# A table of numbers sets the order of the look-ahead work in two attention stages, and two copies per head become DMA transfers

## The chip, the cores and the metric

The kernel runs on the 8 cores of one Trainium2 chip. The cores are independent: cores 2b and 2b+1 both work on batch b, compute the first layer and the attention of the second layer for all of its 1024 tokens, and split only the last part (each owns 512 tokens). A time is the device time in microseconds of the slowest core for one execution of the whole program. The kernel before takes 1445.39 us (median of three, 1443.9 to 1445.74).

## The reference, cut to what matters

Two layers, each with two parts, on activations of 4 batches x 1024 tokens x 128 channels. Every part is `x = x + gate * part(layernorm(x) * (1 + scale) + shift)`:

```
layer 0, part 1: a selective scan (32 heads)
layer 0, part 2 ("moe"): 8 heads of 64, causal attention with gated expert values
    sel = argmax(sigmoid(x @ w_gate)) over 8 experts, per token and head; gm = onehot(sel) * gate
    values = einsum('bhne,ehdk,bnd->bhnk', gm, value_experts, x)
    attn = softmax(causal(q*scale @ k.T));  out = attn @ values
    out = einsum('bhne,ehkd,bhnk->bhnd', gm, output_experts, out), summed over heads
layer 1, part 1 ("att"): 16 heads of 64, causal attention, plain values  V = x @ P_v
layer 1, part 2: a small attention (16 heads of 8) and a top-2 mixture of 8 experts
```

The change lies in the two parts with 64-wide heads, "moe" and "att". The value of a token in the moe part is a product with all 8 experts (512 columns), multiplied by the one-hot gate, and summed over the experts.

## The kernel before, in words

Heads go in pairs (h = 0, 1): moe has 4 rounds r of one pair, att has 8. The tokens are 8 blocks of 128 (NT = 8). For a head, a round needs:

- **qk**: keys and queries, 128 rows x 1024 tokens in two PSUM banks, each of 3 matmuls (a product in three parts, high and low halves). ACT copies the halves of each bank to KA and QA (`ka`, `qa`), DVE writes the remainders to the other half of KA and to QB (`kl`, `ql`).
- **twice**: ACT copies QA's rows 0 to 63 into its rows 64 to 127; **dup**: ACT copies KA's rows 0 to 63 to KB. Every tile below reads the first, every score the second.
- **tiles** x{h}{i}{f}: 12 matmuls per head of query block i with key half f, whose row maxima DVE takes from PSUM (`tensor_reduce`, L1674) into `mcol`; after the last one DVE merges two columns (**M**), PE transposes the maxima (**last**), and DVE writes them as eight extra rows of QB (**R**), so that scores come out with their maximum subtracted.
- **V**: values. In moe V{c}{h} is one block of 128 tokens: 3 matmuls of 512 columns, a DVE product with the gate (L1683), and a sum over experts, by DVE for even c (L1643), by POOL for odd c (three adds). In att V is one bank per head, 8 matmuls of 64 columns (L1344), copied by ACT.
- **scores** in 16 slots u = 2j + h: s{u} on PE (keys of block j against all queries from it on; L1367, L1368), then an exp on ACT (e{u}, L1528), then an add into `acc` on POOL (a{u}, L1601); **weighted** p{j} on PE (L1384) follows in slot 2j + 3. At the end ACT copies the output from PSUM (`o`), PE sums `acc` over partitions (**tail**, L1395), ACT makes the reciprocal (ln, exp), and DVE multiplies (`n`, L1692); all that from "tail" on stands in the next round's slots 1 to 3.

Everything but scores, weighted and tail is **look-ahead**: while round r runs, its slots hold the qk, tiles and V of round r + 1. `plan(moe)` says in which slot and in which of its three parts (before the scores, after them, after weighted): head 0's qk in slot 0, its tiles and V in slots 3 to 7, head 1's qk in slot 8, the rest in 9 to 15. What round 0 needs is computed before it in an **opening** (`first_plan`: the steps of both heads in turn), and the last round has no look-ahead. Each engine issues its own steps in the program's order and waits on counters: `m_pe`, `m_dve`, `m_act`, `v_pool` for look-ahead steps, `s_*` and `t_*` for scores and tails. Within slot u ACT issues the exp first, then the look-ahead steps of the slot, sorted by kind.

The scores use PSUM banks 2 to 5, the output 0 and 1. Look-ahead steps of head 0 take banks 6 and 7 in turn, those of head 1 banks 6, 7, 2, 4 (2 and 4 are free from slot 8 on, when no score reaches the first half of the queries). In the opening head 0 takes banks 0 and 1, head 1 banks 3 and 5. The weights of round r + 2 are split into high and low parts by ACT in slot 6 and by POOL in slot 8 (`round_weights`, `rest_of_weights`).

## Time and profile before

| | |
|---|---|
| median of three | 1445.39 us |
| profiled execution | 1442.35 us, its span 1440.6 us |
| moe opening, first qk to first exp | 478.8 to 538.3 us |
| moe rounds 0, 1, 2 (first exp to first exp) | 56.0, 55.5, 58.0 us |
| moe round 3 (last) | 25.1 us |
| att opening, first qk to first exp | 843.1 to 870.6 us |
| att rounds 0 to 6 | 290.3 us in all |
| att round 7 (last) | 25.1 us |

A round is told by its first exp (L1528, 128x1024), since ACT does it soon after the round's first scores. PE is busy for 85% of the span, DVE for 61%. A busy PE in the profile has modelled ends: two matmuls on each other's heels overlap in it, and one that runs at half clock is as busy as one at full clock.

### The profile page before, as it was taken

The numbers are of one execution on the slowest core, as the hardware profiler recorded it, in microseconds if no ns is written. First come the engines' busy times: TensorE is split into PE (matmuls) and PEld (weight loads), VectorE is DVE, ScalarE is ACT, GpSimd is POOL, SyncE is SP. The second block draws the span as 40 slices with busy tenths as digits, with TensorE's granted clock in tenths as the row PEclk, the third lists the DMA queues.
The fourth block names the chain that finished last, engine by engine and source line by source line (L and its number), as shares of the span: only waits on it lengthen the run. The fifth ranks groups of instructions, "written<-read, shape, count | busy, mean of one in ns | idle before, by whom it ended". The sixth has DMA issues, their size and how long they took to land.

```text
span 1440.6 us, 20879 instructions; the slowest of 8 cores (1431.8 to 1440.6 us)
## 1 busy us (share of the span) xinstructions
PE 1221.7 (85%) x6136; PEld 703.4 (49%) x6136; DVE 879.0 (61%) x1334; ACT 665.7 (46%) x889; POOL 613.9 (43%) x509
## 2 busy tenths in 40 slices
PE   5779999999997468888889978999999987788867
PEld 2567776767664344544533345555555543122223
DVE  4877878778883776776524464555555523677322
ACT  4347475666653414334410044455555542267723
POOL 8645555565552437666530005555455572000000
PEclk8668899999999699899979988899999998689969
DMA  5000000000000100100000000000000001000000
GB/s 162 13 2 2 3 2 4 2 4 3 3 3 7 32 19 1 48 1 1 1 1 30 11 15 7 6 7 7 7 7 1 1 22 51 0 1 1 1 1 7
DMA packets 8747, 17.80 MB, mean 12 GB/s; under 512 B 3200, under 2 KB 5120, under 8 KB 8096
## 3 DMA queue, kind: packets, MB, share of 16 engines
q1 hardware_dynamic: 8640, 16.47, 3.9%
q8 instruction: 55, 0.90, 0.3%
q14 instruction: 52, 0.43, 0.1%
HBM read 15.81 MB, written 0.66 MB: 11 GB/s over the span
## 4 chain that ended last, share of the span: by engine, by line
PE 62%; DVE 14%; issue 12%; ACT 11%; DVEq 0%; DMA 0%; ACTq 0%; POOL 0%; POOLq 0%
PE PS L1384 7%; PE PS L1349 5%; PE PS L1441 4%; PE PS L1367 4%; PE PS L1368 3%; PE PS L723 3%; PE PS L644 2%; PE PS L1894 2%; PE PS L646 2%; PE PS L645 2%; DVE arena L1674 2%; PE PS L1916 2%; PE PS L1395 2%; PE PS L760 2%; PE PS L1880 2%
## 5 line engine op out<-in xcount | busy, mean ns | idle before, releaser
L1601 POOL TENSOR_TENSOR arena<-arena 128x896 f32<-128x896 f32 (+6 forms) x168 | 215.3, 1296 | 112.3 <-ACT arena L1528 111.6
L1528 ACT ACTIVATE arena<-PS 128x1024 f32<-128x1024 f32 (+3 forms) x192 | 124.8, 650 | 275.5 <-PE PS L1368 149.8
L1674 DVE TENSOR_REDUCE arena<-PS 128x1 f32<-128x512 f32 (+3 forms) x288 | 150.2, 551 | 115.8 <-PE PS L1352 102.6
L1349 PE MATMUL PS<-KA,QA 128*128 128x512 f32 (+3 forms) x288 | 114.8, 433 | 49.4 <-DVE arena L1674 20.1
L1367 PE MATMUL PS<-QA,KA 128*128 128x512 f32 (+3 forms) x288 | 120.8, 420 | 7.4 <-DVE QB L1637 5.3
L1384 PE MATMUL PS<-arena 128*64 128x512 f32 (+3 forms) x576 | 119.6, 530 | 1.5 <-ACT arena L1528 1.5
L1349 PEld LDWEIGHTS PS<-KA,QA 128*128 128x128 f32 x288 | 59.2, 210 | 106.7 <-issue 103.2
L1597 POOL TENSOR_TENSOR arena<-arena,one_col 128x1024 f32<-128x1024 f32 x24 | 45.0, 1894 | 148.2 <-ACT arena L1528 86.7
L1368 PE MATMUL PS<-QB,KB 72*128 72x512 f32 (+3 forms) x288 | 103.7, 361 | 0.0
L2029 DVE TENSOR_REDUCE arena<-PS 128x1 f32<-128x512 f32 x128 | 82.5, 685 | 27.5 <-PE PS L1894 26.8
L1843 POOL TENSOR_TENSOR arena<-arena 128x512 f32<-128x512 f32 x4 | 5.1, 1272 | 171.9 <-ACT arena L1965 171.9
L1075 DVE TENSOR_TENSOR arena<-PS,arena 128x512 f32<-128x512 f32 x64 | 44.1, 689 | 55.7 <-PE PS L723 45.0
L723 PE MATMUL PS<-arena 128*128 128x256 f32 x256 | 73.9, 414 | 4.6 <-ACT arena L908 2.5
L1984 ACT ACTIVATE arena<-PS 128x1024 f32<-128x1024 f32 x64 | 64.4, 1024 | 26.9 <-PE PS L1905 26.8
L1367 PEld LDWEIGHTS PS<-QA,KA 128*128 128x128 f32 x288 | 59.6, 207 | 30.1 <-issue 27.8
L898 ACT ACTIVATE arena<-PS 128x512 f32<-128x512 f32 x64 | 38.2, 596 | 74.8 <-PE PS L711 64.8
L1717 DVE TENSOR_TENSOR arena<-arena,PS 128x1024 f32<-128x1024 f32 x36 | 43.6, 1221 | 46.0 <-PE PS L1430 38.0
L1441 PE MATMUL PS<-arena 128*128 128x512 f32 x128 | 65.2, 634 | 4.2 <-DVE arena L1717 4.2
L1692 DVE TENSOR_TENSOR arena<-arena 128x1024 f32<-128x1024 f32 x12 | 25.2, 2101 | 62.9 <-ACT arena L1513 62.9
L1894 PE MATMUL PS<-arena,scan_w 64*128 64x512 bf16 x128 | 47.5, 429 | 17.7 <-DVE arena L2029 17.5
L1087 DVE SCALAR_TENSOR_TENSOR arena<-arena,PS 64x64 f32<-64x64 f32 x192 | 53.8, 280 | 13.0 <-PE PS L735 1.8
L556 POOL TENSOR_TENSOR arena<-arena 128x1024 f32<-128x1024 f32 x16 | 38.0, 2372 | 52.7 <-DVE arena L1054 52.7
(346 smaller groups left out, 2897.3 us busy)
## 6 DMA issues: line engine op xcount, KB each, us to landing
scan_w<-in_proj SPq DMA_DIRECT2D x3, 1024.0 KB, 13.6
arena<-in_moe_v SPq DMA_DIRECT2D x4, 512.0 KB, 5.5
arena<-in_moe_out SPq DMA_DIRECT2D x4, 512.0 KB, 5.3
scan_w<-in_ffn_experts SPq DMA_DIRECT2D x1, 2048.0 KB, 11.1
scan_w<-in_scan_out SPq DMA_DIRECT2D x1, 1024.0 KB, 18.8
arena<-in_att_qk SPq DMA_DIRECT2D x8, 128.0 KB, 2.1
arena<-in_mod SPq DMA_DIRECT2D x1, 768.0 KB, 7.6
xT<-in_x SPq DMA_DIRECT2D x1, 512.0 KB, 4.9
```

The source lines that it names most:

```text
L723: last = mm(bank(5)[:, 2 * P * k:2 * P * k + 2 * P], Bro[par][:, P * c:P * c + P], Cblk[:, c].rearrange("n h t -> n (h t)"), start=True, s ...
L1349: last = mm(B[:, 0:k1 - k0], QA[:, par, h, P * i:P * i + P], KA[:, par, h, k0:k1], start=True, stop=not diag, skip_group_check=True)
L1367: mm(o, KA[:, par, h, P * j:P * j + P], QA[:, par, h, q0:q1], start=True, stop=False, skip_group_check=True)
L1368: last = mm(o, KB[0:KR, par, h, P * j:P * j + P], QB[0:KR, par, h, q0:q1], start=False, stop=not diag, skip_group_check=True)
L1384: last = mm(bank(i)[64 * h:64 * h + 64, q0 - HALF * i:q1 - HALF * i], V1[:, par, j, h, :], Pq[:, j % 2, h, q0:q1], start=(j == 0), stop=(j ...
L1441: last = mm(bank(i), wo_e[:, r % 2, e, :], v2(masked[:, e % 2, :])[i], start=(n == 2), stop=(n == NOUT), skip_group_check=True)
L1528: act.activation(Pq[:, j % 2, h, P * j:T], bank(2 + 2 * h, 2)[:, P * j:T], ACT.Exp).then_inc(*S.s_act.step(f"e{u}"))
L1601: pool.tensor_tensor(acc[:, h, P * j:T], acc[:, h, P * j:T], Pq[:, j % 2, h, P * j:T], ALU.add).then_inc(*S.s_pool.step(f"a{u}"))
L1674: dve.tensor_reduce(dst, B[:, 0:n], AX.X, ALU.max).then_inc(*S.m_dve.step(name))
L1894: mm(bank(6 + h), Qs[g][a][row, P * i:P * i + P], v2(Ks[g][a])[f][row], start=True, stop=True, tile_position=(64 * h, 0)).then_inc(*fm_pe. ...
L1984: act.activation(P4[:, k % 2, 2 * a:2 * a + 2].rearrange("p a t -> p (a t)"), bank(2 + 2 * a, 2), ACT.Exp).then_inc(*fa_act.step(f"e{u}"))
L2029: dve.tensor_reduce(mhalf[:, 2 * a + h, f, i:i + 1], bank(6 + h), AX.X, ALU.max).then_inc(*fm_dve.step(f"x{a}{n}{h}"))
```

## The change

The rules of `plan` and `first_plan` are replaced by two tables of text, `SLOTS` and `OPENING`, one for moe and one for att. A token is a step and its head; the bar parts the three places of a slot; a step that ends in "-" is of the running round itself ("late"), all others are of the next. Six values of moe are late: V60, V21, V20, V30, V40 in slots 1 to 4 and V61 in slot 7. Banks are given in turn by age to every step (`bank_turns`), not by head. In moe rounds both heads' qk stand in slot 0; in att head 0's stands in slot 0 and head 1's in slot 4. The opening of moe puts V01 first and the transposes of the gates ("turn0") behind V11, ahead of every tile. Besides:

- twice and dup are `dma_start` on ACT's queue, 64 rows x 4 KB each; tiles wait for `qd_dma`, scores for `kb_dma`.
- V of att is one bank per four blocks and both heads: 4 matmuls of 128 columns (L1344 was 8 of 64), twice per round.
- The gates are read in place; the packed copy `gmp` is gone.
- M stands behind the last tile of its head, `last` waits for its bank too; `weighted` waits for the values of its own block.
- The weights of round r + 2 are split in slots 12 (ACT) and 13 (POOL), and SP loads them once all values of round r are computed.
- In the last round of each part the adds of odd slots are DVE's, not POOL's.

```diff
+        SLOTS = {
+            True: (
+                " |  | qk1 qk0 twice0",
+                " | V10 V00 x010 twice1 | x020 V60-",
...
+        OPENING = {
+            True: (
+                "V01 qk1 qk0 dup1 V00 V11 turn0 x100 x110 x000 x030 x010 V10 x150 x041 x120 "
...
+                at = min(banks, key=lambda b: -2 if p >= 0 and b in (2, 4) and holder.get(b, (None, -1))[1] != p else age[b])
...
+                                take((what, h, r, f), p, (6, 7, 2, 4) if u >= NT and what != "last" else (6, 7))
...
                     if what == "qk":
-                        if h:
-                            pe.wait_ge(*S.s_act.upto("e7", r - 1))
...
+                        pe.wait_ge(S.dma[r % 2], (r // 2 + 1) * 32)
+                        pe.wait_ge(*S.w_pool.upto("lo", r))
+                        pe.wait_ge(*S.h_dve.upto("h1"))
                         for f in range(2):
...
+                            bank_free(what, h, r, f)
...
-                if item == (0, 0):
+                if item == OPENS[moe][h, r]:
                     pe.wait_ge(*S.m_dve.upto(f"ql{h}1", r))
-                    pe.wait_ge(*S.m_act.upto(f"qd{h}", r))
+                    pe.wait_ge(S.qd_dma[h], 16 * (r + 1))
...
-                        for c in range(NT):
-                            last = mm(B[:, HD * c:HD * c + HD], hT[:, P * c:P * c + P], wv[:, par, h, 0], start=True, stop=True)
+                        pe.wait_ge(S.dma[par], (r // 2 + 1) * 32)
+                        for c in range(4 * h, 4 * h + 4):
+                            last = mm(B[:, P * (c - 4 * h):P * (c - 4 * h) + P].rearrange("t (h k) -> t h k", h=2),
+                                      hT[:, P * c:P * c + P], wv[:, par, :, 0], start=True, stop=True)
...
-                        pe.wait_ge(*S.m_act.upto(f"kb{g}" if r == 0 else "kb1", r))
+                        pe.wait_ge(S.kb_dma[g], 16 * (r + 1))
...
                     elif what == "twice":
                         act.wait_ge(*S.m_act.upto(f"qa{h}1", r))
-                        act.activation(QA[HD:P, par, h], QA[0:HD, par, h], ACT.Copy).then_inc(*S.m_act.step(f"qd{h}"))
+                        act.dma_start(QA[HD:P, par, h].bitcast(F32), QA[0:HD, par, h].bitcast(F32)).then_inc(S.qd_dma[h], 16)
                     elif what == "dup":
-                        act.activation(KB[0:HD, par, h], KA[0:HD, par, h], ACT.Copy).then_inc(*S.m_act.step(f"kb{h}"))
+                        act.wait_ge(*S.m_act.upto(f"ka{h}1", r))
+                        act.dma_start(KB[0:HD, par, h].bitcast(F32), KA[0:HD, par, h].bitcast(F32)).then_inc(S.kb_dma[h], 16)
...
-                    if u == 6 and p + 2 < S.n:
+                    if u == 12 and p + 2 < S.n:
                         round_weights(act, S, p + 2)
...
+                    if h == 0 or r < S.n - 1:
+                        add(u, j, h, r)
+                    maxima(steps_in(moe, p, u))
+                    if u == 13 and p + 2 < S.n:
                         rest_of_weights(pool, S, p + 2)
...
-                dve.tensor_copy(gmp, pair_gates(p)).then_inc(*S.gmp.step("gmp"))
...
+                    if u % 2 and r == S.n - 1:
+                        add(u, u // 2, r)
+                    maxima(steps_in(moe, p, u))
                     if u == 3 and behind:
                         tail(*behind)
```

PE at the start of moe round 1, before: from the second part of head 0's qk in slot 0 to the tail in slot 1 (L644 to L646 qk, L1367 to L1371 scores, L1395 tail).

```order
L644 MATMUL PS<-h_hi,wqk_hi 128x512
L645 MATMUL PS<-h_lo,wqk_hi 128x512
L646 MATMUL PS<-h_hi,wqk_lo 128x512
L1367 MATMUL PS<-QA,KA 128x512
L1368 MATMUL PS<-QB,KB 128x512
L1371 MATMUL PS<-mask_kq,identb 128x128
L1367 MATMUL PS<-QA,KA 128x512
L1368 MATMUL PS<-QB,KB 128x512
L1395 MATMUL PS<-arena,ones_f 64x512 x4
```

And now, from slot 1's scores to the first tile (L1486 to L1490 scores, L643 to L645 with wv two values, L1465 the tile; its mask and the tail follow); the 12 matmuls of both heads' qk, 6 before, stand ahead of these.

```order
L1486 MATMUL PS<-QA,KA 128x512
L1487 MATMUL PS<-QB,KB 128x512
L1490 MATMUL PS<-mask_kq,identb 128x128
L1486 MATMUL PS<-QA,KA 128x512
L1487 MATMUL PS<-QB,KB 128x512
L643 MATMUL PS<-wv_hi,h_hi 128x512
L644 MATMUL PS<-wv_lo,h_hi 128x512
L645 MATMUL PS<-wv_hi,h_lo 128x512
L643 MATMUL PS<-wv_hi,h_hi 128x512
L644 MATMUL PS<-wv_lo,h_hi 128x512
L645 MATMUL PS<-wv_hi,h_lo 128x512
L1465 MATMUL PS<-KA,QA 128x256
```

Two values and the first tile of head 0, which reads the doubled queries, have moved in front of the tail.

ACT in the moe opening, before: from the last copy of qk to the first exp (L1500 twice, L1757 the turned gates, L1502 dup, L1528 exp).

```order
L1492 ACTIVATE QA<-PS 64x512
L1500 ACTIVATE QA<-QA 64x1024 [waits mom_act] x2
L1757 ACTIVATE arena<-PS 64x512 [waits gt_pe]
L1757 ACTIVATE arena<-PS 64x512
L1757 ACTIVATE arena<-PS 8x512 x2
L1502 ACTIVATE KB<-KA 64x1024 x2
L1528 ACTIVATE arena<-PS 128x1024 [waits mos_pe,mos_pool,mov_pool]
```

And now (L1638 dup, L1910 the turned gates, L1635 twice, L1664 exp):

```order
L1627 ACTIVATE QA<-PS 64x512
L1638 DMA KB<-KA 64x1024 [waits mom_act]
L1910 ACTIVATE arena<-PS 64x512 [waits gt_pe]
L1910 ACTIVATE arena<-PS 64x512
L1910 ACTIVATE arena<-PS 8x512 x2
L1635 DMA QA<-QA 64x1024 [waits mom_act]
L1638 DMA KB<-KA 64x1024 [waits mom_act]
L1635 DMA QA<-QA 64x1024 [waits mom_act]
L1664 ACTIVATE arena<-PS 128x1024 [waits mos_pe,mos_pool,mov_pool,mom_dve]
```

Both heads' twice, a DMA now, has moved behind the turned gates.

PE in slots 2 and 3 of att round 0, before (L1344 the value of a head), and below it the whole of slot 3's look-ahead now with the weighted step between (L1465 tiles, L1519 weighted):

```order
L1367 MATMUL PS<-QA,KA 128x512
L1368 MATMUL PS<-QB,KB 128x512
L1344 MATMUL PS<-arena,hT 128x64 x8
L1367 MATMUL PS<-QA,KA 128x384
L1368 MATMUL PS<-QB,KB 128x384
```

```order
L1465 MATMUL PS<-KA,QA 128x512
L1465 MATMUL PS<-KA,QA 128x256
L1468 MATMUL PS<-mask_qk,identb 128x128
L1519 MATMUL PS<-arena 64x512 x4
L1465 MATMUL PS<-KA,QA 128x128
L1468 MATMUL PS<-mask_qk,identb 128x128
L1486 MATMUL PS<-QA,KA 128x256
```

Tiles begin a slot earlier, and the values have left this place: they stand in slots 1 and 9, with four matmuls each.

## Rows read from the trace of the kernel before

**Rows 1.** Busy us of each engine, share of the span, instructions.

```profile
PE 1221.7 (85%) x6136; PEld 703.4 (49%) x6136; DVE 879.0 (61%) x1334; ACT 665.7 (46%) x889; POOL 613.9 (43%) x509
```

**Rows 2.** Busy time by stretch: length, PE, PEld, DVE, ACT, POOL, granted clock, DMA.

```profile
538.30:594.30 56.00, 47.01 (x215) 28.80 (x214) 38.71 (x61) 21.33 (x31) 36.31 (x42) 0.93 0.03 8
594.30:649.80 55.50, 46.89 (x224) 28.07 (x223) 41.16 (x62) 23.17 (x34) 37.15 (x42) 0.96 0.08 24
649.80:707.80 58.00, 48.75 (x224) 28.33 (x222) 40.99 (x61) 21.86 (x32) 34.20 (x40) 0.94 0.00 1
707.80:732.90 25.10, 21.85 (x115) 10.41 (x114) 1.66 (x1) 13.26 (x19) 21.96 (x16) 0.97 0.00 1
...
995.90:1037.50 41.60, 37.94 (x208) 22.40 (x207) 22.96 (x37) 23.11 (x34) 22.32 (x17) 0.96 0.02 5
```

**Rows 3.** Timeline of moe round 1: start, us, instruction, idle before, releaser.

```profile
605.31 2.61 DVE L1692 TENSOR_TENSOR arena<-arena 128x1024 f32<-128x1024 f32 x1
608.53 0.76 PE L1349 MATMUL PS<-KA,QA 128*128 128x512 f32 x1 [1.79 <-DVE arena L1674]
627.96 0.47 PE L644 MATMUL PS<-wv_hi,h_hi 128*128 128x512 f32 x1 [1.47 <-DVE QB L1637]
631.01 0.30 PE L1349 MATMUL PS<-KA,QA 128*128 128x128 f32 x1 [1.57 <-ACT QA L1500]
647.31 0.27 PE L1318 MATMUL PS<-ident,arena 128*8 128x128 f32 x1 [2.27 <-DVE arena L1634]
```

**Rows 4.** Timeline of att rounds 1 and 3.

```profile
917.04 1.90 PE L1344 MATMUL PS<-arena,hT 128*128 128x64 f32 x16
...
1009.75 0.47 PE L1349 MATMUL PS<-KA,QA 128*128 128x512 f32 x1 [1.94 <-DVE arena L1674]
```

**Rows 5.** Stretch behind that wait in att round 3, columns as above.

```profile
1011.20:1014.60 3.40, 3.40 (x9) 0.96 (x9) 0.98 (x2) 1.75 (x2) 1.81 (x1) 0.50 0.00 0
```

**Rows 6.** A 128-column f32 product in the scan, timeline.

```profile
205.82 1.05 PE L735 MATMUL PS<-arena 128*128 128x128 f32 x8
```

**Rows 7.** Groups of moe round 1 on DVE and ACT: count, busy, mean ns, idle before.

```profile
L1683 DVE TENSOR_TENSOR arena<-PS,arena 128x512 f32<-128x512 f32 x16 | 10.9, 682 | 4.0 <-PE PS L646 4.0
L1643 DVE TENSOR_REDUCE arena<-arena 128x64 f32<-128x512 f32 x8 | 8.5, 1063 | 0.2
L1674 DVE TENSOR_REDUCE arena<-PS 128x1 f32<-128x512 f32 x12 | 8.1, 681 | 3.6 <-PE PS L1352 1.8 <-PE PS L1349 1.7
...
L1491 ACT ACTIVATE KA<-PS 64x512 fp32r<-64x512 f32 x4 | 2.4, 594 | 0.1
...
L1500 ACT ACTIVATE QA<-QA 64x1024 fp32r<-64x1024 f32 x2 | 2.1, 1057 | 0.1
```

**Rows 8.** DMA issues by line: count, KB each, median us from issue to landing.

```profile
arena<-in_moe_v SPq DMA_DIRECT2D x4, 512.0 KB, 5.5
...
arena<-in_ffn_out SPq DMA_DIRECT2D x1, 256.0 KB, 3.2
out<-x_own SPq DMA_DIRECT2D x1, 256.0 KB, 2.1
```

**Rows 9.** Timeline of the moe opening.

```profile
488.90 2.19 DVE L1784 TENSOR_TENSOR arena<-arena 128x512 f32<-128x512 f32 x1
495.35 0.44 PE L1349 MATMUL PS<-KA,QA 128*128 128x128 f32 x1 [10.62 <-DVE QB L1660]
500.27 3.10 PE L1745 MATMUL PS<-ident,arena 128*64 128x128 f32 x16
505.30 2.17 ACT L1757 ACTIVATE arena<-PS 64x512 bf16<-64x512 f32 x4 [17.82 <-PE PS L1748]
538.27 1.03 ACT L1528 ACTIVATE arena<-PS 128x1024 f32<-128x1024 f32 x1 [28.76 <-PE PS L1368]
```

**Rows 10.** Timeline of the last moe round.

```profile
724.71 0.49 ACT L1528 ACTIVATE arena<-PS 128x384 f32<-128x384 f32 x1 [0.91 <-POOL arena L1601]
739.08 1.23 DVE L1692 TENSOR_TENSOR arena<-arena 128x1024 f32<-128x1024 f32 x1 [23.56 <-ACT arena L1513]
```

433 lines of the change are left out of this document (271 added, 162 removed), and 2 rows, old and new, of the table OPENING.

## The prediction

> **What bounds the kernel now.** The profiled execution took 1442.35 us, its span 1440.6. I read the busy shares first: PE is busy for 85% of it [rows 1]. Then the stretches. The change touches only the moe and att parts: 59.5 us of moe opening, moe rounds of 56.0, 55.5 and 58.0 us, a last one of 25.1, 27.5 us of att opening, seven att rounds that make 290.3 us, and a last one of 25.1 [rows 2]. Everything else should keep its time.
>
> What a round must cost on PE can be read from the last round, which has only scores, weighted and tail and is nearly gapless at its start. A steady moe round adds 16 values, 24 tiles and two qk. Its row has PE busy for 46.9 of 55.5 us and DVE for 41.2; the att row has PE busy for 37.9 of 41.6 and DVE for 23.0 [rows 2]. So moe rounds wait in both directions between PE and DVE, and att rounds are PE's.
>
> The timeline tells where PE waits. In moe round 1 four waits stand out: 1.79 us for a row maximum, 1.47 for the R step of head 0, 1.57 for ACT's doubling of the queries, 2.27 for the M step at the round's end, 7.1 us in all [rows 3]. The first has its cause in the row above it: DVE's multiplication `n` took 2.61 us in the middle of head 0's tiles, while PE had filled both banks. In att rounds the same `n` costs PE 1.94 us [rows 4], and right behind it PE got half its clock (1.2 GHz) for 3.4 us [rows 5], which costs another 1.7 us. In att the rows of rounds 2 to 6 read alike, 41.1 to 41.6 us with a granted clock of 0.96, as the one shown [rows 2].
>
> **Att rounds.** (1) Values: the two heads' value steps are 8 matmuls each of 64 columns, 16 records and 1.90 us per head [rows 4]. Now there are 4 matmuls of 128 columns per step. Eight records of a 128-column product took 1.05 us in the scan [rows 6], so the width costs nothing visible and a step costs 1.05: 2 x 0.85 = 1.7 us less. (2) The wait behind `n`: in the table head 0's tiles around slot 3 are few, and behind `n` comes head 1's qk, which PE can do without DVE; the 1.94 us go, and with them the 1.7 us at half clock. (3) At the round's end `last` of head 1 has the weighted step p6 ahead of it and only p7 behind, and the 1.57 us that moe's first tile of head 1 waits for ACT has its like in att (about 1 us); head 1's twice stands three slots ahead of its first tile now. I take 1 us for both. What comes new: x030, in slot 2, waits for the doubled queries. From the round's start, PE needs 1.0 us for s0 and 1.4 for qk; ACT does e0 until 2.3 and four copies of 0.59 [rows 7] until 4.7, issues, and with 3.0 us of landing (below) PE may go at 7.7, where it would be at 7.2: 0.5 us. And six steps stand in a row in slot 9, at 0.2 to 0.9 us on PE and 0.3 to 0.7 on DVE; I allow 1.6 us there and for small latencies. Sum: 1.7 + 1.94 + 1.7 + 1.0 - 0.5 - 1.6 = 4.2 us per round, seven rounds: **-29.4**. Bounds: only the values' 1.7 (-11.9), and 5.7 without the allowance (-40).
>
> **Moe rounds.** Here I walked one round slot by slot with the durations of rows 3 and 7. The start is worse than before: PE does s0 until 1.0 and two banks of qk until 2.5, then stops, as the other two need banks 6 and 7 back. ACT copies from 2.3 on, 0.6 us each, DVE follows with 0.69 each, and PE ends qk at 6.5 instead of 3.9 without waits. DVE ends its splits at 8.6. s1 and two values bring PE to 9.3; x010 wants head 0's doubled queries, which ACT issues at 7.8 and which land at 10.7 or so. Idle on PE: about 5 us, all in slots 0 and 1, and behind it the tail, 6 us later than now, which holds POOL's first add. POOL has 36 to 37 us of work in a round [rows 2]; it starts at 13 and ends at 50, so it just fits. What follows has two bounds. On DVE, the row's 41.2 us less 5.5 of splits and 1.2 of an R are 34.5, so the round can't end before 8.6 + 34.5 = 43.1, and with some 3 us in which DVE waits, 46. On PE, 55.5 less the 7.1 of waits and 2.2 lost to the clock (0.96) are 46.2, some of which are small waits that may stay; with the 5 us above it is 51.2. I take 50.5 us per round, nearer to PE's bound, since the idle start may bring a stretch of half clock, worth 1.7: 151.5 us against 56.0 + 55.5 + 58.0 = 169.5, so **-18.0**. The four waits of now are gone in this walk, since `last` stands in slots 11 and 15 with work around it. Bounds: nothing gained (0), and 46 us (-31).
>
> **Moe opening.** The gates end on DVE at 491.1 and the first tile runs at 495.35 now; the turn starts at 500.27, its copies on ACT end at 507.5, and DVE is all but full until the first exp at 538.27 [rows 9]. Changed: V01, then 8 splits of 0.7, V00 and V11 fill DVE until 501.4; the turn can start at 499.7, its copies end near 507, and only then ACT issues twice. First tile at 510, 15 us later than now, with DVE idle for 9 us. Against that DVE loses six products (4.1), five sums (5.3) and the gates' copy (0.9), which go into the running rounds. What DVE has left from 510.6 on: 24 maxima, 8.1 us for the wide ones [rows 7] and 5.0 for the narrower, seven products at 0.68, one sum, two R at 1.2 and two M, 22 us; e0 waits for V41's sum, the last of them: 510.6 + 22 + 1.9 of small waits = 534.5. **-3.8**, between +2 and -8.
>
> **Att opening.** Both twice are issued behind the eight copies, where ACT did the first in 1.06 us [rows 7]; the landing takes 3.0, the values no longer fill PE meanwhile, and DVE, which sets the pace behind it, starts later: **+1.2**.
>
> **Last rounds.** Five late values stand in moe's slots 1 to 4, where PE has no gap, 0.7 us each, and the sixth in slot 7: +4.2. Both last rounds lose exps that wait for POOL's add, 0.91 us in the row, the second of five such waits that make some 3 us [rows 10]; I put half of it on the path: -1.5 each. So **+2.7** and **-1.5**. DVE's adds read two SBUF operands, as `n` does, and `n` took 1.23 us alone [rows 10] and 2.61 beside a POOL add [rows 3]. The Trainium skill (SBUF — State Buffer, "SBUF: two separate sides") says that such a DVE instruction and a GpSimd one shut each other out for their whole length; the trace agrees. By it the adds of two engines would still run one after the other and the -1.5 would fall to zero in both rounds, 3 us more in the sum.
>
> **The DMA copies.** No SBUF-to-SBUF transfer is in the trace. 256 KB took 2.1 and 3.2 us to land, and 512 KB 5.5 [rows 8]; I take 3.0 for these 256 KB, between 2.1 and 5.5. ACT gets back 4 x 1.06 us a round less four issues, but ACT is busy for 23.1 of 41.6 us [rows 2], so this is worth nothing by itself. What counts is the wait at twelve places: ten round starts (head 0's first tile) and two openings, each at about 1 us per us of landing. Both ends: -11 at 2.1, +30 at 5.5. The dups are read half a round later, and cost nothing. A page speaks against this edit: the Trainium skill (SBUF — State Buffer, "Door 1: The DMA port swizzle") has 64 partitions reach 8 of 16 ports, some 218 GB/s, with about 2 us fixed; by it a copy takes 3.2 us, against ACT's 1.06 us in the trace, and the sum would be 2 us higher.
>
> **Sum.** -29.4 - 18.0 - 3.8 + 1.2 + 2.7 - 1.5 = -48.8 us. 1442.35 - 48.8 = 1393.6; the median of before is 3.0 us above its profiled execution, so **1397 us**.
>
> **Rivals.** (A) Att rounds gain only the narrower values: another wait takes the place of that for `n`, for instance DVE in slot 9, and brings the half clock with it. For it speaks that each gap near 2 us had it behind it. -11.9 in place of -29.4: 1414. (B) Moe rounds gain nothing: the stop in slots 0 and 1 is longer than walked, as everything (copies, splits, DMA, tail, POOL's adds) hangs on one chain there, and POOL, which has 37 us to do behind it, ends too late: 1397 + 18 = 1415. (C) Copies land as late as the 512 KB loads, 5.5 us: 1427. (D) Slower: the landing takes so long that it eats the gain. Place: x010 in moe and x030 in att, at each round's start; price 12 us per us; it decides from 3.0 + 48.8 / 12 = 7.1 us on. With 8 us the time is 1457. Against it: nothing of this size in the trace lands so late. (E) The table closes what I allowed for: no new gap in att (-1.6 x 7), no half clock in moe (-1.7 x 3): 1381. (F) The gains are all given back by waits between engines that the walk does not see, and the time stays: 1445.
>
> **How the numbers follow.** Forecast 0.43, A 0.17, B 0.13, C 0.07, D 0.04, E 0.14, F 0.02. The forecast's own range is 1388 to 1406. With A, B, E and C it reaches from 1379 to 1429; D, F and the tails are outside. This kernel's measurement tells about 0.2% (3 us) from no change: faster 0.93, same 0.02, slower 0.05.
>
> **What would show it.** Right: att rounds of 37 us from first exp to first exp, without a wait of 2 us in slots 4 to 6; moe rounds of 50 to 51 us with PE idle for some 5 us in slots 0 and 1 and DVE busy for over 38; first moe tile near 510 us; a twice landing in about 3 us. Wrong: landings of over 5 us, moe rounds over 54 us, att rounds over 40 us, exps in slots 8 to 15 waiting for POOL, or half clock more often than now.

## The result, and the profile after

| | before | after |
|---|---|---|
| time, us (median, lowest to highest) | 1444.7 (1443.9 to 1445.74) | 1376.79 (1375.77 to 1427.13) |
| ratio, 95% interval | | 0.9527 [0.9508, 0.9546] |
| profiled execution, us | 1442.35 | 1376.5 |

The changed kernel is 4.7% faster. The forecast was 1397 us and its range began at 1379, so the time lies 20 us under the forecast and 2 us outside the range. (The highest time is of a run in which one die was disturbed; such runs are left out of the ratios, and of the time of e10 below.)

The stretches of the profile after, with the same columns as [rows 2]: length, PE, PEld, DVE, ACT, POOL, granted clock, DMA share, GB/s. In order: moe opening from the end of the gates, the three running moe rounds, the last one, the first att round, a later one, and the last one up to its last exp.

```profile
486.70:530.60 43.90, 26.04 (x106) 18.61 (x106) 29.34 (x50) 2.19 (x5) 11.42 (x22) 0.68 0.09 19
530.60:580.00 49.40, 43.68 (x210) 26.14 (x208) 39.21 (x60) 17.28 (x28) 34.12 (x38) 0.97 0.15 36
580.00:630.20 50.20, 45.44 (x223) 26.68 (x223) 40.90 (x61) 19.32 (x30) 37.13 (x44) 1.00 0.19 56
630.20:681.30 51.10, 46.90 (x223) 26.99 (x224) 40.62 (x61) 18.11 (x27) 35.60 (x44) 0.97 0.10 22
681.30:707.30 26.00, 25.79 (x129) 13.39 (x129) 19.70 (x19) 12.14 (x18) 13.47 (x12) 1.00 0.00 1
848.00:884.00 36.00, 33.62 (x184) 19.89 (x183) 21.57 (x36) 17.21 (x29) 22.02 (x17) 0.98 0.15 34
955.20:991.20 36.00, 34.57 (x192) 19.74 (x191) 23.27 (x37) 19.09 (x31) 21.98 (x17) 1.00 0.16 36
...
1097.60:1118.90 21.30, 21.30 (x111) 10.18 (x111) 11.13 (x8) 12.25 (x18) 10.76 (x8) 1.00 0.01 0
```

Against [rows 2] two things stand out. The att row went from 41.6 to 36.0 us: PE is busy 3.4 us less, idle 2.2 us less, and the granted clock went from 0.96 to 1.00. It is 1.00 in every att round but the first (0.98). And the moe rounds went from 55.5 to 50.2 us with DVE as busy as before.

What is left of waiting in that att round, from PE's timeline (start, us, instruction, idle before it, releaser):

```profile
962.15 0.47 PE L1465 MATMUL PS<-KA,QA 128*128 128x512 f32 x1 [0.80 <-DMA QA<-QA]
```

That is x030 waiting for the doubled queries of its head. The other two gaps of this round are 0.38 and 0.25 us, ahead of the two `last`. No gap stands in slot 9.

The start of moe round 1, the same view:

```profile
583.38 0.47 PE L643 MATMUL PS<-h_hi,wqk_hi 128*128 128x512 f32 x1 [1.65 <-DVE QB L1796]
...
584.82 0.47 PE L643 MATMUL PS<-h_hi,wqk_hi 128*128 128x512 f32 x1 [0.50 <-DVE QB L1796]
...
588.44 0.47 PE L643 MATMUL PS<-wv_hi,h_hi 128*128 128x512 f32 x1 [0.85 <-DVE QB L1796]
...
590.15 0.35 PE L1465 MATMUL PS<-KA,QA 128*128 128x256 f32 x1 [0.77 <-DMA QA<-QA]
```

Three waits for DVE's splits and one for the transfer, 3.8 us in slots 0 and 1, and behind them only one of 0.4 us. The 7.1 us of [rows 3] are gone. In all PE is idle for 4.8 us of this round (8.6 before) and busy for 45.4 (46.9), at a granted clock of 1.00 (0.96).

The transfers (KB each, median us from issue to landing):

```profile
KB<-KA ACTq DMA_DIRECT2D x24, 256.0 KB, 2.9
QA<-QA ACTq DMA_DIRECT2D x24, 256.0 KB, 2.9
```

**Sum of the parts**, from profiled execution to profiled execution (65.9 us):

| part | forecast | measured |
|---|---|---|
| up to the first exp | -3.8 | -7.7 (slowest cores); -4.6 (median of eight cores) |
| three moe rounds | -18.0 | -18.7 (169.5 to 150.8) |
| last moe round and att opening | +2.7 + 1.2 | +3.8 (162.9 to 166.7) |
| seven att rounds | -29.4 | -40.7 (290.3 to 249.6) |
| last att round and all behind it | -1.5 | -2.6 (279.7 to 277.1) |

So 11.3 of the 17.1 us missed lie in the att rounds and 3.9 ahead of the first exp. The forecast's other 3.0 us are those that I added for the median of before over its profiled execution; after, the median is only 0.3 above it.

### The profile page after: what moved, and what is told of

The parts are those of the page before. It is cut to its first block, busy times and chain, and to the rows that moved or that the text cites. A ratio compares the mean times of both kernels' runs of the same rounds, so it can differ in the third digit from the quotient of the medians.

```text
span 1374.7 us, 20947 instructions; the slowest of 8 cores (1371.4 to 1374.7 us)
## 1 busy us (share of the span) xinstructions
PE 1163.2 (85%) x5969; PEld 661.8 (48%) x6008; DVE 899.9 (65%) x1346; ACT 617.4 (45%) x841; POOL 591.7 (43%) x493
## 4 chain that ended last, share of the span: by engine, by line
PE 57%; DVE 14%; ACT 14%; issue 11%; DMA 3%; DVEq 0%; ACTq 0%; POOLq 0%
PE PS L1519 7%; PE PS L1574 5%; PE PS L1465 4%; PE PS L1486 4%; PE PS L1487 3%; DMA QA<-QA 2%; DVE arena L1809 2%; PE PS L2047 2%; PE PS L643 2%; PE PS L2069 2%; PE PS L722 2%; DVE arena L2182 2%; PE PS L2033 2%; PE PS L645 2%; PE PS L644 2%
## 5 line engine op out<-in xcount | busy, mean ns | idle before, releaser
L1664 ACT ACTIVATE arena<-PS 128x1024 f32<-128x1024 f32 (+3 forms) x192 | 124.6, 650 | 241.8 <-PE PS L1490 108.4
L1744 POOL TENSOR_TENSOR arena<-arena 128x896 f32<-128x896 f32 (+6 forms) x154 | 196.0, 1288 | 68.9 <-ACT arena L1664 68.4
L1486 PE MATMUL PS<-QA,KA 128*128 128x512 f32 (+3 forms) x288 | 118.8, 413 | 2.5 <-DVE QB L1777 2.4
L1465 PE MATMUL PS<-KA,QA 128*128 128x512 f32 (+3 forms) x288 | 102.0, 407 | 15.6 <-DMA QA<-QA 14.2
L1519 PE MATMUL PS<-arena 128*64 128x512 f32 (+3 forms) x576 | 114.1, 502 | 0.7 <-issue 0.5
L1740 POOL TENSOR_TENSOR arena<-arena,one_col 128x1024 f32<-128x1024 f32 x22 | 41.3, 1893 | 155.0 <-ACT arena L1664 88.9
L1487 PE MATMUL PS<-QB,KB 72*128 72x512 f32 (+3 forms) x288 | 100.6, 350 | 0.0
L2182 DVE TENSOR_REDUCE arena<-PS 128x1 f32<-128x512 f32 x128 | 82.6, 686 | 27.2 <-PE PS L2047 26.3
L1465 PEld LDWEIGHTS PS<-KA,QA 128*128 128x128 f32 x288 | 54.6, 198 | 66.5 <-issue 62.8
L722 PE MATMUL PS<-arena 128*128 128x256 f32 x256 | 70.5, 398 | 7.1 <-ACT arena L907 4.1
L1867 DVE TENSOR_TENSOR arena<-arena,PS 128x1024 f32<-128x1024 f32 x36 | 43.6, 1221 | 46.8 <-PE PS L1563 38.9
L1486 PEld LDWEIGHTS PS<-QA,KA 128*128 128x128 f32 x288 | 57.5, 200 | 24.7 <-issue 22.8
L1487 PEld LDWEIGHTS PS<-QB,KB 72*128 72x128 f32 x288 | 55.7, 194 | 2.3
## 6 DMA issues: line engine op xcount, KB each, us to landing
scan_w<-in_scan_out SPq DMA_DIRECT2D x1, 1024.0 KB, 18.9
```

Source lines behind the costliest of these rows:

```text
L722: last = mm(bank(5)[:, 2 * P * k:2 * P * k + 2 * P], Bro[par][:, P * c:P * c + P], Cblk[:, c].rearrange("n h t -> n (h t)"), start=True, s ...
L1465: last = mm(B[:, 0:k1 - k0], QA[:, par, h, P * i:P * i + P], KA[:, par, h, k0:k1], start=True, stop=not diag, skip_group_check=True)
L1486: mm(o, KA[:, par, h, P * j:P * j + P], QA[:, par, h, q0:q1], start=True, stop=False, skip_group_check=True)
L1487: last = mm(o, KB[0:KR, par, h, P * j:P * j + P], QB[0:KR, par, h, q0:q1], start=False, stop=not diag, skip_group_check=True)
L1519: last = mm(bank(i)[64 * h:64 * h + 64, q0 - HALF * i:q1 - HALF * i], V1[:, par, j, h, :], Pq[:, j % 2, h, q0:q1], start=(j == 0), stop=(j ...
L1664: act.activation(Pq[:, j % 2, h, P * j:T], bank(2 + 2 * h, 2)[:, P * j:T], ACT.Exp).then_inc(*S.s_act.step(f"e{u}"))
```

## Experiments

All times by stretch, in us, read from each kernel's trace as the median of its eight cores: the start of the first exp; the three running moe rounds (the medians of the three added up); from the last moe round's first exp to att's first exp; the median running att round; and from the last att round's first exp to the end (most of it a stage that no edit touches).

| kernel | time | ratio to before, 95% | first exp | 3 moe rounds | to att | att round | rest |
|---|---|---|---|---|---|---|---|
| before | 1444.7 | | 533.9 | 169.7 | 162.8 | 41.3 | 279.7 |
| after | 1376.8 | 0.953 [0.951, 0.955] | 529.2 | 151.0 | 165.8 | 35.6 | 277.9 |
| e1 | 1436.2 | 0.995 [0.992, 0.997] | 533.2 | 170.8 | 162.7 | 41.0 | 278.3 |
| e2 | 1456.4 | 1.007 [1.005, 1.010] | 538.4 | 169.5 | 162.8 | 42.5 | 277.4 |
| e3 | 1376.9 | 0.954 [0.949, 0.958] | 530.0 | 149.5 | 164.9 | 35.2 | 274.0 |
| e4 | 1367.0 | 0.948 [0.944, 0.952] | 528.3 | 147.8 | 164.0 | 35.4 | 275.7 |
| e5 | 1432.2 | 0.986 [0.983, 0.990] | 535.7 | 169.1 | 162.7 | 37.7 | 288.3 |
| e6 | 1401.7 | 0.965 [0.962, 0.969] | 531.2 | 150.4 | 169.6 | 36.7 | 284.5 |
| e7 | 1377.0 | 0.951 [0.945, 0.957] | 529.0 | 146.8 | 164.3 | 35.4 | 280.2 |
| e8 | 1376.0 | 0.949 [0.945, 0.952] | 522.6 | 150.1 | 166.0 | 35.6 | 279.7 |
| e9 | 1391.1 | 0.961 [0.958, 0.964] | 529.8 | 151.0 | 165.0 | 35.6 | 289.5 |
| e10 | 1470.8 | 1.018 [1.015, 1.021] | 533.5 | 178.6 | 163.4 | 44.3 | 284.0 |
| e11 | 1367.1 | 0.946 [0.945, 0.948] | 522.9 | 147.5 | 164.3 | 35.0 | 275.5 |
| e12 | 1377.1 | 0.953 [0.950, 0.956] | 530.4 | 150.6 | 164.8 | 35.6 | 274.6 |
| e13 | 1377.4 | 0.954 [0.949, 0.958] | 529.1 | 150.4 | 165.1 | 35.8 | 275.0 |
| e14 | 1358.2 | 0.940 [0.937, 0.943] | 522.2 | 147.8 | 161.3 | 35.0 | 275.7 |

The last column varies by 15 us between kernels that are nearly equal there, and the experiments ran on four chips. So the verdicts below go by the stretch that an edit touches, and by the time only where it agrees.

**e1: n away from head 0's tiles, in the kernel before.**

```diff
-                    if u == 3 and behind:
+                    if u == (3 if moe else 8) and behind:
                         tail(*behind)
```

> The kernel before, with one thing moved: in the att rounds DVE's multiplication n stands behind slot 8 (behind the splits of head 1) and not behind slot 3; the moe rounds are as before. My theory is that n in the middle of head 0's tiles costs each of the seven running att rounds 1.94 us of waiting and 1.7 us of half clock behind it. Then a round goes from 41.3 to about 37.7 us, and the time from 1444.7 to about 1419. Rival 1, the half clock has another cause and only the wait goes: 39.4 us per round, 1431. Rival 2, in the order of before another wait takes its place (head 1's first tiles wait for DVE then): 41 us per round, 1443 to 1445.

Measured: rounds of 41.0 us, and in one or two late rounds 37.9 to 38.2. Windows of core 1, att rounds 2 and 6 (columns as in [rows 2]):

```profile
947.50:988.50 41.00, 39.34 (x208) 23.47 (x207) 22.05 (x37) 23.12 (x35) 22.14 (x17) 0.92 0.02 6
1112.00:1149.90 37.90, 36.24 (x208) 21.87 (x206) 21.70 (x37) 22.81 (x33) 21.47 (x16) 1.00 0.00 1
```

The wait behind n is gone in both: PE's idle time is 1.7 us, where the row of before has 3.7. But in the first of them 6.8 us of the round run at half clock (1.2 GHz), twice as long as before. It begins behind a wait of 0.82 us of head 1's first tile for ACT's doubled queries; and the same wait, in the same place, stands in the round that kept its full clock:

```profile
974.47 0.30 PE L1349 MATMUL PS<-KA,QA 128*128 128x128 f32 x1 [0.82 <-ACT QA L1500]
975.10:981.80 6.70, 6.70 (x22) 3.55 (x22) 3.30 (x8) 2.20 (x4) 3.34 (x3) 0.50 0.01 2
```
```profile
1139.04 0.30 PE L1349 MATMUL PS<-KA,QA 128*128 128x128 f32 x1 [0.82 <-ACT QA L1500]
1139.60:1146.40 6.80, 6.80 (x42) 3.87 (x40) 5.68 (x13) 3.04 (x6) 4.83 (x5) 1.00 0.00 0
```

So the round has the time of rival 2 (41 us), but by the way of rival 1: the wait goes, no other takes its place, and the half clock stays, twice as long. The half clock was not n's alone, and one wait does not decide it. The trace of before shows as much. Its first att round has no wait behind n, and behind that same wait of 0.82 us for ACT (at 897.92) it has 6.9 us at half clock:

```profile
898.50:905.40 6.90, 6.90 (x24) 3.71 (x22) 3.23 (x7) 2.25 (x4) 3.25 (x3) 0.51 0.00 1
```

**e2: the wider value steps alone, in the kernel before.**

```diff
-    for c in range(NT):
-        last = mm(B[:, HD * c:HD * c + HD], hT[:, P * c:P * c + P], wv[:, par, h, 0], start=True, stop=True)
+    for c in range(4 * h, 4 * h + 4):
+        last = mm(B[:, P * (c - 4 * h):P * (c - 4 * h) + P].rearrange("t (h k) -> t h k", h=2),
+                  hT[:, P * c:P * c + P], wv[:, par, :, 0], start=True, stop=True)
```

(ACT's copy of the bank is changed to fit.)

> The kernel before, with one thing changed: att's value steps are 4 matmuls of 128 columns each (both heads of four chunks), not 8 of 64. By the term of my sum each of 7 rounds loses 2 x 0.85 us: rounds of 39.6 us, time 1444.7 - 12 = 1433. Rival: the value step of head 0 stands in slot 3 beside n, so what it gives up is waited for again behind n, and only head 1's 0.85 us are left: 40.4 us per round, 1439. Rival: 128 columns cost twice as much as 64 on a half-clock PE, and nothing is gained: 1445.

Measured: slower than before. The first att round gained 2.4 us (38.9), the others take 42.4 to 44.4. The wait behind n in core 2, att round 2, and that round's window:

```profile
969.06 0.47 PE L1350 MATMUL PS<-KA,QA 128*128 128x512 f32 x1 [2.19 <-DVE arena L1675]
```
```profile
955.20:998.10 42.90, 37.82 (x192) 21.08 (x191) 23.26 (x37) 23.11 (x34) 22.57 (x17) 0.92 0.02 5
```

PE is idle for 5.1 us (3.4 in the same round of before) and gets a granted clock of 0.92 (0.96 before). All expectations missed. Work taken from PE where it waits for others came back as waiting, and here it cost clock too. The seven rounds cost 6 us. The other 4.5 us of its time lie ahead of the first exp, where the edit changes nothing: in this profile all eight cores had a granted clock of 0.81 for some 120 of the 160 us up to 192 us (see the last section).

**e5: both, in the kernel before.**

> The kernel before with both: att's value steps as 4 matmuls of 128 columns, and DVE's n behind slot 8. Alone, the first cost 10 us and the second gave 9, and in both the half clock took 3.1 to 3.3 us of most rounds. Theory 1: the half clock needs some idle time of PE beside a value step of 64 columns or a wait near 2 us; with neither, the rounds run at full clock: 36.24 us busy less 1.7, with 1.7 idle, 36.2 us, time 1445 - 7 x 5.2 = 1409. Theory 2: any wait near 0.8 us behind the value step of head 1 brings it, as in e1: 39.3 us per round, 1431. Theory 3: the two simply add up: -9 + 10, 1446.

Measured: 37.7 us behind the first round on five of the eight cores. One core (4) stayed near 41 us to the end, and two (6 and 7) took 41 to 43 us in the first four rounds and 37.7 in the last three. The five lie between theories 1 (36.2) and 2 (39.3). One round each of cores 0, 4 and 6:

```profile
934.96:972.62 37.66, 34.56 (x190) 20.15 (x190) 21.70 (x38) 23.11 (x35) 22.14 (x17) 1.00 0.02 7
```
```profile
1023.30:1064.10 40.80, 37.69 (x192) 21.59 (x191) 21.95 (x37) 23.12 (x34) 22.21 (x17) 0.92 0.03 7
```
```profile
904.90:946.40 41.50, 39.73 (x192) 23.06 (x191) 21.82 (x37) 23.20 (x34) 22.11 (x17) 0.81 0.02 5
```

PE's work at full clock is now that of the changed kernel (34.56 against 34.57 us). What the order of before still costs is 3.1 us of idle, of which 1.7 to 2.0 are head 1's wait for ACT's copy, and on core 4 the half clock, which from its third round on comes in each round at the same place (27 to 34 us into it). Cores 6 and 7 are another case: they had no such stretch in that round but 0.81 for all of it. By the seven att rounds alone (median cores, 290.3 us before) e2 costs 6 us and e1 gives 8.5, and together they give 25: they do not add up.

**e6: the narrow value steps again, in the changed kernel.** (As e2, undone.)

> The changed kernel with att's value steps as 8 matmuls of 64 columns each again (four chunks of both heads, column half by column half), at the same places. By the term of my sum a round gets 1.7 us longer and stays at full clock: 37.3 us, time 1377 + 12 = 1389. Rival: steps of 64 columns bring the half clock back at their place, worth 1.7 to 3.4 us more per round: 39 to 40.7 us, time 1401 to 1413.

```profile
928.00:964.80 36.80, 36.16 (x208) 21.57 (x207) 23.76 (x37) 19.20 (x30) 22.36 (x17) 1.00 0.16 35
```

Full clock in all rounds behind the first, so in this table the steps of 64 columns don't bring the half clock. A round costs 1.1 us more, not 1.7: PE is busy 1.6 us longer but idle 0.4 to 0.8 less, since the longer step of slot 1 fills the wait for the transfer. The time, 1401.7, is in the rival's range, but not by the rival's way: it holds 7 us more in the untouched stage, and 4 us more on the way to att. The latter are half clock in att's opening, where the narrow steps stand too:

```profile
828.40:845.40 17.00, 16.45 (x66) 13.50 (x66) 9.05 (x19) 1.19 (x2) 0.00 (x0) 0.50 0.23 47
```

In the changed kernel the half clock at this place ends after 3.4 us.

**e3: slot 9 spread.**

```diff
-                " | x061 x100 V1 x140 x120 x160 | x150",
-                "x110 | x071 | ",
-                " | x070 | x130 last0 x171",
+                " | x061 x100 | V1",
+                "x110 x140 | x071 | x120",
+                "x160 | x070 x150 | x130 last0 x171",
```

> The changed kernel, with att's slot 9 emptied: x140, x120, x160 and x150 stand in slots 10 and 11 instead. I allowed 1.6 us per round for the crowding of slot 9 and for small waits. If that allowance was for nothing, rounds stay at 35.7 us and the time at 1377, within 1 us. If slot 9 did cost up to 1.6 us a round, they fall to 34.1 and the time to 1366. If the table needs those tiles early so that last of head 0 and then head 1 are in time, rounds rise by 0.5 to 1 us: 1381 to 1384.

Rounds fall from 35.6 to 35.2 us. The row of slot 9 cost 0.4 us, not 1.6; the time, 1376.9 in the median of runs from 1371 to 1383, does not resolve 3 us.

**e13: n among head 1's tiles, in the changed kernel** (`if u == (3 if moe else 9)`).

> The changed kernel with DVE's n of the att rounds behind slot 9, between head 1's tiles, and not behind slot 3. PE has four banks there and the tail waits in slot 9's DVE work. Theory 1, n among tiles stops PE by 1.9 us and the half clock follows: 39 us per round, 1401. Theory 2, it stops PE and the clock stays full: 37.5 us, 1390. Theory 3, the four banks and the weighted steps cover it: 35.6 to 36 us, 1377 to 1380.

Theory 3: 35.8 us, full clock. In this table even the place among the tiles costs only 0.2 us; that the four banks of head 1's tiles are the reason is likely, but no run tests it.

**e4 and e7: the doubled copies on ACT again, both or only twice.**

```diff
-    act.dma_start(QA[HD:P, par, h].bitcast(F32), QA[0:HD, par, h].bitcast(F32)).then_inc(S.qd_dma[h], 16)
+    act.activation(QA[HD:P, par, h], QA[0:HD, par, h], ACT.Copy).then_inc(*S.m_act.step(f"qd{h}", r))
```

(dup is changed back in the same way in e4, and stays a transfer in e7.)

> The changed kernel, with all doubled copies (twice and dup) as ACT operations again, at the same places of the table. In the changed kernel PE waits 14.2 us in 12 times for the DMA copies, which land 2.9 us after their issue; ACT's copy takes 1.06. Theory 1: these waits shrink by some 1.8 us each where they are long and vanish in att, ACT's extra 2.4 us per round lie in its idle time, and the kernel is faster by 8 to 14 us: about 1366. Theory 2: the copies stand on ACT ahead of exps (the dups in slots 6 and 13), each delays an exp by up to 1.06 us on which PE waits, 2 a round in 11 rounds: slower by 5 to 15 us, about 1387. Theory 3: both cancel, within 3 us of 1377.

> The changed kernel with only twice (the doubled queries) as an ACT operation; dup stays a DMA transfer. If the whole cost of the transfers is PE's wait for the doubled queries, this gives all that e4 gave or up to 2 us more, since ACT is spared the two dups per round: 1365 to 1367. If ACT's dups helped in e4 by some other way, 1370 to 1377.

Windows of e4 (core 1) and e7 (core 0), a moe and an att round each:

```profile
577.20:626.60 49.40, 45.36 (x223) 26.63 (x223) 40.81 (x61) 23.11 (x33) 37.12 (x44) 1.00 0.10 35
...
911.00:946.40 35.40, 34.46 (x192) 19.81 (x191) 24.48 (x37) 22.79 (x34) 23.02 (x17) 1.00 0.02 6
```
```profile
624.30:672.60 48.30, 45.24 (x223) 26.66 (x224) 40.74 (x61) 20.27 (x30) 35.60 (x45) 1.00 0.06 12
942.00:977.40 35.40, 34.47 (x192) 19.84 (x191) 24.48 (x37) 21.09 (x33) 22.96 (x17) 1.00 0.10 22
```

ACT's copies are the better ones: e4 is 9.8 us faster than the changed kernel (theory 1), 1 us per moe round, 1.3 in the first att round, 0.2 in the others, 1 in the opening and 1.8 on the way to att. The remaining 2.2 us lie in the stage that it doesn't touch, so the edit is worth 7 to 8. e7 gains about the same in every stretch that it touches, so the wait for the doubled queries is the whole cost of the transfers, and the dups are indifferent. Its time shows nothing of it: cores 4 to 7 spent 284.5 to 284.9 us in the last column, cores 0 to 3 275.8. That is the clock, below.

**e10: the transfers alone, in the kernel before.** (The edit is the reverse of e4's.)

> The kernel before with its doubled copies as DMA transfers on ACT's queue, at the same places; nothing else. Its att rounds wait 1.1 us for ACT's doubled queries of head 1, its moe rounds 1.57. Theory 1: a transfer lands 2.9 us after an issue of 0.47, where ACT's copy took 1.06, so each of these waits grows by 2.3 us, less what ACT gains by no copy: att rounds from 41.3 to 43.3 and moe rounds from 56.4 to 58.5 us, time 1445 + 14 + 6 + 3 in the openings = 1468. Theory 2: ACT's spare 2.4 us per round bring the issue forward by as much as the landing is late: within 3 us of 1445. It tells how much of the new table's gain is spent on carrying the transfers.

PE's wait for head 1's doubled queries in an att round, and that round:

```profile
1037.06 0.44 PE L1350 MATMUL PS<-KA,QA 128*128 128x128 f32 x1 [2.85 <-DMA QA<-QA]
```
```profile
1006.20:1050.60 44.40, 38.98 (x208) 23.27 (x207) 23.22 (x37) 19.20 (x30) 22.41 (x17) 0.92 0.13 28
```

In the same round of before this wait is 1.1 us; now it is 2.85, and the granted clock fell from 0.96 to 0.92: 3 us per round, in moe as in att. Theory 1, and dearer per round than it had priced (2 us); the time, 1470.8, is near its 1468. The order of before would have given up some 25 us for the transfers. Under the new table they cost 0.2 us per att round behind the first, and 7 to 8 us in all.

**e8: both twice of the moe opening ahead of the gates' turn.**

```diff
-                "V01 qk1 qk0 dup1 V00 V11 turn0 x100 x110 x000 x030 x010 V10 x150 x041 x120 "
-                "x020 V31 twice1 x151 x040 dup0 x141 V50 x051 x130 V51 x070 x050 x060 x161 x171 "
-                "x160 x071 x061 x170 x140 last0 twice0 last1 V70 V71 V41 "
+                "V01 qk1 qk0 twice1 twice0 dup1 V00 V11 turn0 x100 x110 x000 x030 x010 V10 x150 x041 x120 "
+                "x020 V31 x151 x040 dup0 x141 V50 x051 x130 V51 x070 x050 x060 x161 x171 "
+                "x160 x071 x061 x170 x140 last0 last1 V70 V71 V41 "
```

> The changed kernel; in the moe opening both twice stand right behind qk0, ahead of the gates' turn, and not behind V31 and last0. In the changed kernel the first tiles wait 3.29 and 1.62 us for these transfers, since ACT issues them behind the turn. Theory: both waits go and the first exp comes 3 to 4.9 us earlier (529.2 us, median over the cores, to about 525.5), the time falls to about 1373. Rival: DVE's 24 maxima, 7 products and the POOL adds behind them have their own pace and the first exp stays within 1 us: 1377.

In the changed kernel ACT issues its transfers only behind the turn's copies, and two tiles wait:

```profile
505.14 0.44 PE L1465 MATMUL PS<-KA,QA 128*128 128x128 f32 x1 [3.29 <-DMA QA<-QA]
...
507.79 0.45 PE L1465 MATMUL PS<-KA,QA 128*128 128x128 f32 x1 [1.62 <-DMA QA<-QA]
```

Both waits are gone in e8, and the first exp comes 6.7 us earlier (522.6 against 529.2), more than the 4.9 that they were long; DVE, which had stood idle behind them, does not pace the opening by itself. The clock has a part in it: from the end of the gates to the first exp it is 0.68 in the changed kernel and 0.78 in e8 (core 0, 489.0 to 525.3 us).

**e9: the last rounds' adds on POOL alone.**

> The changed kernel with all adds of the two last rounds on POOL again, as before. I put 1.5 us on DVE's adds in each last round; from the two profiles the last att round went from 25.1 to 23.0 us. Theory 1: that is DVE's doing, and the last att round rises to 24.5 to 25 us and the moe one by as much, time 1377 + 3.5 = 1380. Theory 2, DVE's and POOL's adds keep each other waiting and the shorter round has another cause: both stay within 0.5 us, 1377.

Windows of the last moe round and the last att round, each from its first exp to its last, of e9:

```profile
680.40:705.90 25.50, 25.50 (x129) 13.57 (x129) 10.46 (x12) 12.15 (x18) 22.19 (x18) 1.00 0.00 1
1095.60:1119.10 23.50, 22.29 (x111) 10.55 (x111) 1.66 (x1) 12.24 (x18) 20.12 (x13) 0.97 0.01 2
```

Against 26.0 and 21.3 us in the changed kernel: DVE's adds give 2.2 us in att and cost 0.5 us in moe. There PE is busy for all of the 25.5 us with the late values, so no exp had time to wait for POOL. The time of e9, 1391.1, is 11 us over its expectation (1380), and the excess is in the last column: all eight cores had a clock of 0.81 for some 117 us there.

**e11, e12 and e14: the combined kernel, and the changed one again.** e11 is e7 + e8 + e3, with each twice of the att opening right behind its qk; e14 puts the adds of moe's last round back on POOL as well; e12 is the changed kernel itself.

> The changed kernel with four edits together: twice as ACT operations (as e7), both twice in the moe opening ahead of the gates' turn (as e8), in the att opening each twice right behind its qk, and att's slot 9 spread (as e3). By the median cores of those runs: moe opening -6 us, moe rounds -3, att rounds 35.6 to 35.1 (-3.5) and the first one -1.3, att opening -1.5; 15 us in all, time 1362. If the edits of the openings and the copies pay for the same wait only once, 1366. The stage behind the att part, which no edit touches, moved by up to 9 us between cores of single runs (275.7 to 284.8), so a time near 1370 would say that this swing has eaten half.

> The changed kernel once more, unchanged, on the chip of e13 and e14. If the clock of 0.81 behind the att part belongs to the kernel, its profile shows it on all cores again, with the stage at 277 to 279 us and the time at 1377 within 1 us. If it belongs to the run or the chip, the stage lies anywhere between 274 and 285 us and the time between 1372 and 1383.

> The combined kernel of e11 with one more edit: the adds of the last moe round on POOL alone (in e9 that round took 25.5 us with POOL alone and 26.0 with DVE's adds), those of the last att round on both, as in the changed kernel (21.3 us against 23.5). Theory: 0.5 us less than e11 in the last moe round, 1367 to 1366. If the stage behind the att part runs at 0.81, some 9 us more.

e14 takes 1358.15 us, ratio 0.9402 [0.9373, 0.943]; the changed kernel, run on the same chip in that comparison (e12), 1377.14 us, 0.9529 [0.9498, 0.9559]. So the combined kernel beats both. e14 came out 8 us under its expectation, and e11 5 over the lower of its two; of the 9 us between their times their profiled executions show only 1.7 (1359.9 and 1358.2). e12 has no 0.81 in its last stage (274.6 us), so that clock does not belong to the kernel. The rounds of e14:

```profile
576.20:625.60 49.40, 45.22 (x222) 26.61 (x223) 40.81 (x61) 21.44 (x31) 37.24 (x43) 1.00 0.15 46
676.00:701.40 25.40, 25.40 (x129) 13.55 (x129) 10.46 (x12) 12.12 (x18) 22.13 (x18) 1.00 0.00 1
942.30:977.30 35.00, 34.38 (x192) 19.97 (x191) 23.53 (x37) 21.11 (x33) 23.04 (x17) 1.00 0.10 22
```

In att PE is idle for 0.6 us of a round: nothing is left there but to take work from PE. From the last moe round's first exp to att's it needs 3.0 us less than e11. Of these 0.5 are the adds; the rest goes with the clock of that stretch (core 0: 0.94 against 0.91), and what moved it is open.

## Why the prediction missed its range

**The step that failed: the allowance in the att rounds.** "Six steps stand in a row in slot 9 ...; I allow 1.6 us there and for small latencies." By the rows, the waits fell by 2.2 us (3.66 to 1.43 us of idle). My terms for waits gave 1.94 + 1.0 - 0.5 = 2.44, so what the allowance stood for was 0.2 us in this round, and e3 puts 0.4 us on slot 9. The seven rounds together, before and after:

```profile
870.60:1160.90 290.30, 267.95 (x1436) 160.93 (x1435) 159.06 (x258) 159.81 (x236) 155.49 (x118) 0.94 0.02 4
```
```profile
848.00:1097.60 249.60, 240.70 (x1323) 137.85 (x1322) 161.61 (x258) 131.13 (x207) 154.26 (x118) 1.00 0.16 35
```

PE's idle time fell by 13.5 us. My terms for waits made 17.1, so the allowance of 11.2 us measured 3.6: 7.6 of the 11.3 us missed are this term (0.3 are rounding). Without them the whole range would have lain 7.6 us lower, with the result in it.

**A second size: the clock of the first two rounds.** PE's busy time fell by 27.2 us, where values and clock, 3.4 us a round, made 23.8. The other 3.4 us are half clock. I priced all seven rounds like rounds 2 to 6 (0.96), and the first two had more of it:

```profile
870.60:911.90 41.30, 39.52 (x200) 24.39 (x200) 21.10 (x36) 21.44 (x32) 22.16 (x17) 0.87 0.02 5
911.90:954.60 42.70, 39.32 (x208) 23.76 (x207) 23.20 (x37) 23.15 (x35) 22.31 (x17) 0.92 0.02 6
```

So the bound "5.7 without the allowance (-40)" came out nearly (-40.7), but partly by this second term. Rival E named the case without the allowance, at a chance of 0.14 and 1381 us; it should have weighed more, since no row stood behind 1.6.

**Values, 1.7 us per round.** PE's busy time has it (1.6, e6 against after). The round gets 1.1 shorter by it, since part of a longer step fills the wait for the transfer.

**The wait behind n and the half clock, 1.94 + 1.7.** Both went; the clock is 1.00. The reason was half wrong. I tied the half clock to the wait behind n; e1 took that wait away and the half clock moved to another one and doubled. "Each gap near 2 us had it behind it", as rival A says, does not hold either: the gap of 2.27 us in [rows 3] is followed by a clock of 1.00 (647.3 to 651.0 us). In the new table, whose waits behind the first round are 0.8 us or less, the half clock is gone on every core. But small waits are not needed for that: in e5, with two waits of 0.6 and one of 1.7 to 2.0, five cores kept the full clock and core 4 did not. What decides it stays open.

**Ends of the round (1.0) and x030 (-0.5).** The first went; x030 waits 0.80 us.

**Moe rounds.** -18.7 against -18.0. The walk showed some 5 us of idle in slots 0 and 1; four waits make 3.8. DVE is busy for 39 to 41 us of a round, as said. No run takes the moe table apart, so that the gain comes from the four waits and the clock is read from the rows, and the shares of the late values, of the order, of the gates read in place and of the later weights aren't shown.

**Moe opening.** From the end of the gates to the first exp it took 47.2 us and takes 43.8: -3.4 for a forecast of -3.8. The first tile runs 18.4 us behind the gates, where I had 18.9. The rest of the 7.7 us lies ahead of the change: on the slowest core of each profile the gates end at 491.1 and 486.7. Over the eight cores the first exp lay between 531.3 and 538.3 before and between 527.9 and 530.6 after, so to compare slowest cores adds some 3 us that no edit made. It goes with the clock of the scan, a stage that no edit touches: from 32 to 192 us cores 0 to 3 of before had 0.74 to 0.75 and all other cores of the two profiles 0.86 to 0.90. Against cores 4 to 7 of before (532.8 in the median) the first exp comes 3.6 us earlier.

**Last rounds.** The late values: 25.5 us in e9 against 23.1 before from first exp to last, so +2.4 and not +4.2. PE's work grew by 4.1 us as priced (21.4 to 25.5), but I had put slots 1 to 4 as gapless and left out the 1.6 us for which PE stood idle later in the round, and which are gone. DVE's adds: -2.2 in att, +0.5 in moe, for -1.5 each. The sum +2.7 for moe came out (+2.9) with both terms wrong. Why DVE's adds gain shows in the last att round; of its pairs of adds of 768 and of 640 columns, first DVE's, then POOL's:

```profile
1107.69 2.10 DVE L1848 TENSOR_TENSOR arena<-arena 128x768 f32<-128x768 f32 x1 [0.39 <-ACT arena L1664]
1110.97 1.50 DVE L1848 TENSOR_TENSOR arena<-arena 128x640 f32<-128x640 f32 x1 [1.17 <-ACT arena L1664]
```
```profile
1106.88 2.09 POOL L1744 TENSOR_TENSOR arena<-arena 128x768 f32<-128x768 f32 x1 [1.67 <-ACT arena L1664]
...
1110.24 1.55 POOL L1744 TENSOR_TENSOR arena<-arena 128x640 f32<-128x640 f32 x1 [1.26 <-ACT arena L1664]
```

DVE's adds end 0.82 and 0.68 us behind POOL's (1109.79 against 1108.97, 1112.47 against 1111.79). The rows read as one after the other, but with a second add that takes 0.7 to 0.8 us where POOL's takes 1.5 to 2.1. The Trainium skill (SBUF — State Buffer, "SBUF: two separate sides") has two such instructions shut each other out; the trace agrees with taking turns. What I drew from it, that the gain would then be nothing, was wrong: taking turns is still shorter when one of the two adds takes half as long.

**The transfers.** They landed in 2.9 us for a forecast of 3.0. The estimate by the Trainium skill (SBUF — State Buffer, "Door 1: The DMA port swizzle") was 3.2 us; the trace agrees within 0.3 us. The price of about 1 us per us of landing at each of twelve places was too high: PE waited at twelve places, but 14.2 us in all, 4.9 of them in the moe opening. Taking the transfer away, 2.3 us less at each place (2.9 + 0.5 against 1.06), gave 7 to 8 us where the price makes 28.

## What to carry to other kernels

An allowance for "small latencies" that no row shows is a guess with a sign: when the rows' own terms sum to a bound, forecast near the bound and keep the allowance for the range. And read every round of a loop before you price it by one: here the first two were not like the others. A saving is worth what the wait beside it leaves: measure edits together, since two that cost 6 us and gave 8.5 alone gave 25 in company. Moving a copy from an engine with idle time to a DMA queue lengthened its latency here (2.9 + 0.5 us for 1.06). That cost nothing where nobody waited for the copy (dup), and 7 to 8 us where the next matmul reads it (twice).
